# A graph network's last two passes: three dense tiles of eight, products spread over chunks, and an adjacency kept in HBM

### Which function is being tuned?

```python
def gcn_conv(x, src, dst, ew, W, b, n):
    h = x @ W
    deg = segment_sum(ew, dst, n)
    dinv = where(deg > 0, rsqrt(deg), 0.0)
    norm = dinv[src] * ew * dinv[dst]
    return segment_sum(h[src] * norm[:, None], dst, n) + b
...
z = prelu(gcn_conv(z, src, dst, ew, W0, b0, n), prelu_w)   # pass 3
z = prelu(gcn_conv(z, src, dst, ew, W1, b1, n), prelu_w)   # pass 4
```

### What was edited?

`DENSE` goes from 2 to 3, so five tiles of a chunk are gathered. The dense pieces are kept by groups of four chunks (144 columns) in two buffers, instead of turns of eight chunks (192 columns) in one. TensorE's 49 products of a group are cut into four parts, one behind each chunk of the next group, in two PSUM banks by turns. Pass 3 also stores each group's adjacency to HBM (26 groups of 128 x 7200 floats), and pass 4 builds none: SyncE loads it from there, ahead of the products, in the queue that also loads the indices. VectorE puts the adds of the turn before between the one-hots, and reads their node by a load without a runtime bounds check, as `dst_i` is now clamped at both ends. To make room several tiles move into `arena`, and semaphores of the prologue are merged. In pass 0 eight one-hots of 128 columns become one of 1024.

```diff
-DENSE = 2
-TURN = 8
+DENSE = 3
+GROUP = 4
+TURN = 2 * GROUP
...
+        self.g = k // GROUP
+        self.group = i * 2 + self.g
+        self.i, self.first = i, isinstance(i, int) and i == 0
...
-    NS = TURN * DENSE * SLOTS
+    NS = GROUP * DENSE * SLOTS
+    GROUPS = CHUNKS // GROUP
...
+    adjacency = nc.dram_tensor("adjacency", [GROUPS, P, HIS * NS], F32, kind="Internal").ap()
...
-        dense = arena[:, 0:HIS * NS]
+        dense = [arena[:, behind + 7 * CHUNK - HIS * NS:], arena[:, 0:HIS * NS]]
...
-        def first_node(eng, c, t=0):
-
-            return eng.value_load(dst_i[0:1, bass.ds(c * TILES + t, 1)], min_val=0, max_val=N - 1)
+        def first_node(eng, c):
+
+            return eng.value_load(dst_i[0:1, bass.ds(c * TILES, 1)], min_val=0, max_val=N - 1)
+
+        def clamped_node(c, t=0):
+
+            return nc.values_load(dst_i[0:1, bass.ds(c * TILES + t, 1)], engines=(mybir.EngineType.DVE,), min_val=0,
+                                  max_val=N - 1, skip_runtime_bounds_check_because="clamped to 0 .. N - 1 on the chip")
 
         def counts_in(k):
 
             return (psA, psB)[k][:, :].rearrange("p (b s) -> p b s", b=2)[:, :, 0:KEYS // 2]\
                 .rearrange("p b (h w) -> p b h w", w=SLOTS)
 
-        def dense_at(col):
-
-            return dense.rearrange("p (b h s) -> p b h s", b=2, s=NS)[:, :, :, col:col + SLOTS]
+        def dense_at(g, tile):
+
+            return dense[g].rearrange("p (b h s) -> p b h s", b=2, s=NS)[:, :, :, tile * SLOTS:(tile + 1) * SLOTS]
+
+        def adjacency_of(group):
+
+            return adjacency[group] if isinstance(group, int) else \
+                adjacency[bass.ds(group, 1), :, :].rearrange("o p s -> (o p) s")
...
+                        if n == 3 and k % GROUP == GROUP - 1 and not (at.first and at.g == 0):
+                            store_adjacency(Spot(i, 0) if at.g else Spot(i - 1, GROUP))
+                        if n == 4 and k == 0 and at.first:
+                            load_adjacency(Spot(0, 0))
+                            load_adjacency(Spot(0, GROUP))
+                        elif n == 4 and k % GROUP == GROUP - 1 and not at.first:
+                            load_adjacency(at)
                 return turn
+
+            def store_adjacency(at):
+
+                sp.wait_ge(mixed["kept"], at.group * (GROUP * DENSE) + GROUP * DENSE)
+                sp.dma_start(adjacency_of(at.group), dense[at.g]).then_inc(adj_moved[at.g], 16)
+
+            def load_adjacency(at):
+
+                if at.first:
+                    sp.wait_ge(begun, 5)
+                    sp.wait_ge(adj_moved[at.g], 16 * (GROUPS // 2))
+                else:
+                    sp.wait_ge(mixed["applied"], at.group + (GROUPS - 1))
+                sp.dma_start(dense[at.g], adjacency_of(at.group)).then_inc(adj_moved[at.g], 16)
...
+                        if k % GROUP == 0 and not at.first:
+                            act.wait_ge(adj_moved[at.g], i * 16)
                         for t in range(DENSE):
-                            col = (k * DENSE + t) * SLOTS
-                            act.wait_ge(m["counted"], at.c * DENSE + (t + 1 + tiles_before(n)))
-                            A.copy(dense_at(col), counts_in((k * DENSE + t) % 2)).then_inc(m["kept"], 1)
+                            act.wait_ge(m["counted"], at.c * DENSE + (t + 1))
+                            A.copy(dense_at(at.g, k % GROUP * DENSE + t), counts_in((k * DENSE + t) % 2)).then_inc(m["kept"], 1)
...
-            mixed_act(4)
...
-                def dense_sums(i):
-
-                    pe.wait_ge(m["kept"], (i + 1) * (TURN * DENSE) + tiles_before(n))
-                    if not isinstance(i, int):
-                        pe.wait_ge(m["spread"], i * (TURN * DENSE) + (n - 2 + tiles_before(n)))
-                    for h in range(BLOCKS):
-                        ins = M.matmul(psC[:, 0:NS], stage[:, h * D:(h + 1) * D], dense[:, h * NS:(h + 1) * NS],
-                                       start=(h == 0), stop=(h == BLOCKS - 1))
-                    ins.then_inc(m["applied"], 1)
+                def dense_sums(at, part):
+
+                    if part == 0:
+                        if n == 3:
+                            pe.wait_ge(m["kept"], at.group * (GROUP * DENSE) + GROUP * DENSE)
+                        else:
+                            pe.wait_ge(adj_moved[at.g], at.i * 16 + (GROUPS // 2 + 1) * 16)
+                        if not at.first:
+                            pe.wait_ge(m["spread"], at.group * (GROUP * DENSE) + (n - 2 + spread_before(n) - GROUP * DENSE))
+                    for h in range(part * BLOCKS // GROUP, (part + 1) * BLOCKS // GROUP):
+                        ins = M.matmul((psC, psF)[at.g][:, 0:NS], stage[:, h * D:(h + 1) * D],
+                                       dense[at.g][:, h * NS:(h + 1) * NS], start=(h == 0), stop=(h == BLOCKS - 1))
+                    if part == GROUP - 1:
+                        ins.then_inc(m["applied"], 1)
 
                 def turn(i):
                     for k in range(TURN):
-                        dense_counts(Spot(i, k), k)
-                        gathered_sums(Spot(i, k), k)
-                    dense_sums(i)
-                return turn
+                        at = Spot(i, k)
+                        if n == 3:
+                            dense_counts(at, k)
+                        gathered_sums(at, k)
+                        if k >= GROUP:
+                            dense_sums(Spot(i, k - GROUP), k % GROUP)
+                        elif not at.first:
+                            dense_sums(Spot(i - 1, k + GROUP), k % GROUP)
+                def tail():
+                    for part in range(GROUP):
+                        dense_sums(Spot(CHUNKS // TURN - 1, GROUP), part)
+                return turn, tail
...
-                    ins = V.tensor_scalar(S[st.k][:, t * P:(t + 1) * P], dst_row[st.r][:, t * P:(t + 1) * P],
-                                          node_id[st.k][:, 0:1], None, ALU.is_equal)
-                ins.then_inc(l0["spread"], 1)
+                V.tensor_scalar(S[st.k][:, :], dst_row[st.r], node_id[st.k][:, 0:1], None,
+                                ALU.is_equal).then_inc(l0["spread"], 1)
...
-                def dense_hots(at, k):
-
-                    for t in range(DENSE):
-                        b = (k * DENSE + t) % 2
-                        if not (at.first and k * DENSE + t < 2):
-                            dve.wait_ge(m["counted"], at.c * DENSE + (t - 1 + tiles_before(n)))
-                        V.tensor_scalar(lohots[b], iota[:, :], srclo[:, at.column(t)], ew[:, at.column(t)], ALU.is_equal,
-                                        ALU.mult)
-                        V.tensor_scalar(keyhots[b], iotak[:, :], key[:, at.column(t)], None,
-                                        ALU.is_equal).then_inc(m["made"], 1)
+                spread_base = n - 2 + spread_before(n)
+
+                def dense_hot(at, k, t):
+
+                    b = (k * DENSE + t) % 2
+                    if not (at.first and k * DENSE + t < 2):
+                        dve.wait_ge(m["counted"], at.c * DENSE + (t - 1))
+                    V.tensor_scalar(lohots[b], iota[:, :], srclo[:, at.column(t)], ew[:, at.column(t)], ALU.is_equal,
+                                    ALU.mult)
+                    V.tensor_scalar(keyhots[b], iotak[:, :], key[:, at.column(t)], None,
+                                    ALU.is_equal).then_inc(m["made"], 1)
 
                 def thin_onehot(at, k):
 
@@ -1633,46 +1689,50 @@
 
                 def add_gathered(at, spread):
 
-                    to = bass.ds(first_node(dve, at.c), P)
+                    to = bass.ds(clamped_node(at.c), P)
                     dve.wait_ge(s["sums"], at.c + 1)
                     if not isinstance(at.c, int) or at.c > 0:
                         dve.wait_ge(s["added"], at.c)
                     if spread is not None:
-                        dve.wait_ge(m["spread"], spread + (n - 2 + tiles_before(n)))
+                        dve.wait_ge(m["spread"], spread + spread_base)
                     V.tensor_tensor(acc[:, to], acc[:, to], (psD, psE)[at.k][:, 0:P], ALU.add).then_inc(s["added"], 1)
 
-                def add_dense(i, k, t, added):
-
-                    at = Spot(i, k)
-                    node = first_node(dve, at.c, t)
-                    if k == 0 and t == 0:
-                        dve.wait_ge(m["applied"], i + (1 + (n - 3) * (CHUNKS // TURN)))
-                    dve.wait_ge(m["spread"], at.c * DENSE + (t + n - 2 + tiles_before(n)))
+                def add_dense(at, k, t, added):
+
+                    to = bass.ds(clamped_node(at.c, t), SLOTS)
+                    if k % GROUP == 0 and t == 0:
+                        dve.wait_ge(m["applied"], at.group + (1 + (n - 3) * GROUPS))
+                    dve.wait_ge(m["spread"], at.c * DENSE + (t + spread_base))
                     dve.wait_ge(s["added"], added)
```

(102 more changed lines are left out.)

6 lines of the change are left out of this document (3 added, 3 removed).

### What did one profiled run look like?

One profiled execution on the slowest core, in us unless ns is written; L12 is line 12 of the kernel. 1 busy time (PEld: TensorE's weight loads), 2 busy tenths in 40 slices (PEclk: granted clock), 3 DMA queues, 4 the chain that ended last, 5 costly groups with the idle time before them and its releaser, 6 DMA issues.

```text
span 6006.1 us, 92335 instructions
## 1 busy us (share of the span) xinstructions
PE 4022.8 (67%) x23985; PEld 3429.7 (57%) x23985; DVE 3118.8 (52%) x10346; ACT 1622.4 (27%) x3427; POOL 4202.0 (70%) x3756
## 2 busy tenths in 40 slices
PE   3766666666654588888855555555577786687876
PEld 2655555555554577777744444444466665576765
DVE  3655555555542788888851121113355545545455
ACT  3544444444443344444420000000211111111111
POOL 0888888888882577777737777775577774677773
PEclk8888888888877788888867777777799998899998
DMA  6655555555544222222212222221222221222221
GB/s 198 120 104 104 104 106 110 104 104 104 103 72 96 65 55 55 55 55 55 55 44 54 53 53 53 53 53 36 57 53 53 53 53 41 55 53 53 53 53 45
DMA packets 413395, 426.69 MB, mean 71 GB/s; under 512 B 142718, under 2 KB 335846, under 8 KB 413190
## 3 DMA queue, kind: packets, MB, share of 16 engines
q0 software_dynamic: 212992, 247.31, 22.5%
q1 hardware_dynamic: 200198, 177.46, 10.6%
HBM read 337.34 MB, written 87.12 MB: 71 GB/s over the span
## 4 chain that ended last, share of the span: by engine, by line
issue 25%; POOL 23%; PE 20%; DMA 12%; DVE 11%; DVEq 7%; SPq 1%; ACT 1%; POOLq 0%; ACTq 0%
POOL G L597 13%; DMA sums<-G,idx 11%; POOL sums L640 10%; PE psC L1103 7%; DVEq L435 4%; PE psA L1030 4%; PE psC L1040 3%; DVE S L1630 2%; DVE early L1619 2%; PE psE L1093 1%; DVE early L1617 1%; PE psE L1052 1%; PE psD L1045 1%; DVE acc L1653 1%; DVE dloc L1624 1%
## 5 line engine op out<-in xcount | busy, mean ns | idle before, releaser
L597 POOL DMA_INDIRECT G<-table,idx x1664 | 1571.1, 944 | 613.4 <-issue 485.8
L640 POOL DMA_INDIRECT sums<-G,idx x832 | 1429.0, 1718 | 351.8 <-issue 212.4
L615 POOL DMA_INDIRECT G<-table,idx x1248 | 1198.8, 961 | 569.3 <-issue 367.9
L953 PE MATMUL psC<-early,S 128*128 128x128 f32 x832 | 201.1, 419 | 562.3 <-ACT G L777 562.3
L953 PEld LDWEIGHTS psC<-early,S 128*128 128x128 f32 x832 | 174.7, 310 | 579.6 <-issue 579.6
L875 ACT COPY arena<-psA 128x600 f32<-128x600 f32 x208 | 136.9, 658 | 1230.6 <-PE psA L1082 1230.6
L1103 PE MATMUL psC<-arena,stage 128*128 128x192 f32 x2548 | 435.6, 334 | 2.0 <-DVE acc L1653 2.0
L1103 PEld LDWEIGHTS psC<-arena,stage 128*128 128x128 f32 x2548 | 431.8, 197 | 2.9 <-DVE acc L1653 2.9
L1082 PE MATMUL psA<-early 128*128 128x300 f32 x832 | 269.0, 448 | 217.0 <-DVE early L1619 217.0
L1630 DVE TENSOR_SCALAR S<-iota,dloc,ew 128x128 f32<-128x128 f32 x1248 | 354.9, 373 | 30.1 <-DVE dloc L1624 5.5
L1653 DVE TENSOR_TENSOR acc<-acc,psC 128x12 f32 x416 | 69.9, 168 | 576.1 <-PE psC L1103 267.5
(11 more groups left out here) (283 smaller groups left out, 9458.8 us busy)
## 6 DMA issues: line engine op xcount, KB each, us to landing
acc<-in_src_row SPq DMA_DIRECT2D x104, 512.0 KB
arena<-in_dst_row SPq DMA_DIRECT2D x104, 512.0 KB
G<-table,idx POOLq DMA_INDIRECT x2912, 2.5
sums<-G,idx POOLq DMA_INDIRECT x832
sums<-lohot SPq DMA_DIRECT2D x4, 3200.0 KB, 22.3
table<-stage SPq DMA_DIRECT2D x28, 448.0 KB, 3.0
G<-sums SPq DMA_DIRECT2D x16, 448.0 KB, 5.5
early<-table SPq DMA_DIRECT2D x104, 64.0 KB, 4.7
```

Source lines behind the costliest of these rows:

```text
L597: pool.indirect_dma_start(G[st.r][:, t * width:(t + 1) * width], None, tables[n], bass.IndirectOffsetOnAxis(ap=idx[st.r][:, t:t + 1], axis ...
L615: pool.indirect_dma_start(G[at.r][:, t * D:(t + 1) * D], None, tables[n], bass.IndirectOffsetOnAxis(ap=idx[at.r][:, t:t + 1], axis=0)).the ...
L640: pool.indirect_dma_start(sums_dram[t % SUMS], bass.IndirectOffsetOnAxis(ap=idx[st.r][:, t:t + 1], axis=0), G[st.r][:, t * D:(t + 1) * D], ...
L953: ins = M.matmul(half_bank[:, at:at + D], S[st.k][:, t * P:(t + 1) * P], h_win[st.r][:, :], start=True, stop=True)
```

### What were the times without the change?

| | |
|---|---|
| median of 3 runs | 6011.06 us (6005.48 to 6014.42) |
| the profiled execution's own time | 6008.26 us |
| its span in the profile | 6006.1 us |
| GpSimd busy | 4202.0 us (70%) |
| TensorE matmul busy | 4022.8 us (67%) |
| VectorE busy | 3118.8 us (52%) |
| ScalarE busy | 1622.4 us (27%) |
| mean granted TensorE clock | 0.831 |
| HBM read, written | 337.34 MB, 87.12 MB |

### Did it help?

The edit saved 1.1% of the run time.

The changed kernel took 5948.68 us (median of 4 runs, 5942.55 to 5952.28) where the one before took 6012.74 us beside it: ratio 0.989, interval 0.9872 to 0.9909, 64 us less. The profiled execution spans 5947.4 us against 6006.1. The runs of the experiments were taken in two later sessions, in which the kernel before took 6008.0 and 6007.5 us; so differences between them and the changed kernel's 5948.7 are good to some 5 us, and those between stretches of the profiles are the surer ones.

A forecast was written before the change was run, and what follows sets the result against it. The prediction took TensorE to bound pass 3 (80 us more) and GpSimd's gathers pass 4 (130 us less), with 18 us lost waiting for indices: -32 us, so 5980 us, range 5905 to 6075.

The forecast's parts named there:

- the first one, that the diff acts on the last two passes: Whole kernel: the diff acts on passes 3 and 4, where GpSimd sets the pace at 783 us a pass; pass 0 unpriced.
- GpSimd's saving from fewer gathers: Passes 3 and 4: 520 gathers instead of 624, 653 us a pass, at best 130 us less in each.
- Wait for indices behind the two first loads of pass 4: Start of pass 4: two loads stand ahead of the second chunk's indices in one queue, 15 to 20 us lost.
- the loads fit into a group's 25 us: Pass 4: each group loads 3.7 MB at 320 to 370 GB/s, 10 to 12 us of a group's 25.
- TensorE takes over in pass 3: Pass 3: TensorE needs 7.3 us a chunk plus about 1 us of wait, 863 us for the pass, 80 us more.
- The sum: Passes 3 and 4 with the index wait: +80 - 130 + 18 = -32 us, so 5980 us.
- The strongest way to a slower kernel: VectorE-TensorE waits make pass 3 9 us a chunk (+150); loads leave pass 4 saving only 80: 6080 us; chance of slower 0.26.

### Why was the prediction right in its direction and wrong in its size?

The forecast was 5980 us, 32 us less; the kernel took 5948.7 us, 64 less. It lies inside the range given (5905 to 6075), but it comes from another place than forecast: the step that failed is the first one, that the diff acts on the last two passes. It priced the edit of pass 0 at nothing, without a reason, though the diff shows it.

**The main cause of the gain is pass 0, which the forecast left out.** The diff makes one VectorE instruction of 1024 columns out of eight of 128, and the prediction counted only the last two passes. That edit alone, on the kernel before, took it from 6008.0 to 5928.7 us, 79 us less, 67 of them in pass 0; the changed kernel with only that edit taken back took 6056.5 us, 49 more than before. In the profiles of before and after, pass 0 is 63 us shorter and everything behind it 4 us longer. Pass 0 is bound by GpSimd's scatters: in the profiles of eight kernels its length less the scatters' busy time is 268 to 276 us, while the busy time goes from 1359 to 1434. A scatter that starts during VectorE's comparison of two SBUF tensors ends only 1.42 us after it, and the shorter one-hot (0.75 instead of 1.69 us) lets that comparison end sooner: the scatter behind it takes 1.69 instead of 2.63 us where they meet, the mean of all 832 falls from 1718 to 1637 ns, 67 us in all. The Trainium skill, page "GPSIMD Engine Reference", section "Specifications", says that GpSimd shares its SBUF interfaces with VectorE and that instructions in a two-port mode or with two SBUF inputs contend. The traces agree for two inputs: scatters that start during the comparison end 1.415 to 1.421 us after it (medians of eight kernels), and those that start during a sum of two tensors in the same loop 1.415 to 1.505 us after that. An instruction with one input cost time too when put ahead of the comparison (20 us of pass 0 for 104 of 0.57 us), since it postpones it. With the one-hot in a form of middle length, 1.23 us with two tensors as inputs, pass 0 took 1681.3 us, between the 1638.0 after and the 1701.3 before.

**GpSimd's saving from fewer gathers: right.** Forecast was that 624 gathers a pass become 520, at 1.25 us each, 130 us less. In pass 4 first to last gather went from 789.1 to 666.5 us, 123 less with the wait of 15 us at its start in it.

**Wait for indices behind the two first loads of pass 4: right.** 15 to 20 us were forecast; the second chunk's gathers waited 14.6 us, and with loads of 144 columns instead of 7200 the pass was 15.4 us shorter. That the loads fit into a group's 25 us was right too: 12.4 us from issue to landing.

**TensorE takes over in pass 3: right, but mis-sized.** The sum was 7.3 us of work and 1 us of waiting, 8.3 us a chunk and 80 us more for the pass. Ordinary chunks took 8.3 to 8.7 us. The first chunk of each group of four took 10.5 us, and the sum had no term for it. The adds of earlier products stand between the one-hots there, wait for the last product, and their register loads take about 0.75 instead of 0.31 us while 3.7 MB go out to HBM. With these adds put behind the one-hots that chunk takes 8.5 to 8.6 us and the pass falls from 905.1 to 863.6 us; with stores of 144 columns it takes 860.0. As changed, the gap to pass 4 grew by another 15 us, as TensorE now ends its products 28 us after the last gather and not 6, so pass 3 cost 131 us and not 80. That 863.6 is the forecast's 863 is chance: from product to product a chunk still took 8.56 us there and not 8.3, the gathers just end ahead of the products; with the gap the pass cost 89 us.

**The sum.** For the two passes -32 us were forecast and +4 measured. The -63 of pass 0 was not in it. Two misses of opposite sign left the direction standing, which is luck: by the passes that the prediction priced, the kernel would not have become faster.

**The strongest way to a slower kernel** was put as waits between VectorE and TensorE that stretch pass 3 to 9 us a chunk, and loads that hold GpSimd in pass 4. The first is what pass 3 did: 8.97 us on average between gathered products. The second did not happen after the start: no later gather of pass 4 waited over 1 us.

### What carries over to other kernels?

Walk a diff in the order of the program and price each edit in the stage where it acts, also one line in a pass that the rest of it leaves alone: here that line made the whole gain, and on its own beats the change. Where GpSimd's indirect transfers set the pace, look at their durations (1.54 us alone, 2.63 us beside VectorE) and at which long two-tensor instruction they meet, as its end time counts more than VectorE's share. Here the sum of two tensors ahead of the one-hot still holds the sixth scatter of 65 chunks after the change, which takes 2.32 us there on average. Work that waits late, such as an add of the last group's product, should not stand in an engine's order ahead of what another engine needs now: moving three adds behind the one-hots took 41.5 us off the pass.

### What did the runs show of the hardware that was not expected?

A register load from SBUF by VectorE takes 0.31 us, and about 0.75 us on average while a 3.7 MB store from SBUF is under way (up to 1.28).

A scatter that starts during a long two-tensor instruction of VectorE ends a fixed time after it, 1.415 to 1.417 us in the median in three kernels (up to 1.421 for the comparison and 1.505 for the sum in the others); some that start up to a microsecond ahead of it end 0.28 us after it; a one-hot of 1024 columns in one instruction takes 0.75 us where eight take 1.69.

TensorE's granted clock in pass 4 was 0.82 with full loads and 0.93 with loads of 144 columns instead of 7200, for the same instructions. Once a group TensorE stands for some 7 us, and its next products take twice as long, at the lower of its two levels (a granted clock of 0.50 from 5360 to 5363 us and 1.00 from 5366, that is 1.2 and 2.4 GHz). Timeline of the changed kernel:

```profile
5360.21 2.48 PE L1136 MATMUL psE<-S,G 128*128 128x128 f32 x10 [6.86 <-issue]
...
5366.96 1.28 PE L1136 MATMUL psD<-S,G 128*128 128x128 f32 x10
```

It cost nothing here, as GpSimd sets the pace of that pass.

The same pass 3, behind eight instructions instead of one in pass 0, took 951.0 us and not 905.1, with eleven stops of VectorE's instruction stream of 4.6 to 4.7 us, each ending 1.52 to 1.55 us after a packet on the instruction queue had landed, while a store was under way. That a fetch of instructions stood behind the store is likely by this and was not tested. The effects of the two halves of this change, taken alone, are -79 and +49 us and together -64; the 46 us of pass 3 are more than the 34 by which they don't add up.
